# Three attention layers of a gated cross-attention stack: Wo of a quad, its residual add and the split of its next weights stand three to four slots later

## The chip, the cores and the metric

The kernel runs on one core of one Trainium2 chip. The metric is the device time of one execution in microseconds (us). Five engines work side by side, each through its own instructions in order, and wait for one another by semaphores: PE (TensorE, matmul), DVE (VectorE), ACT (ScalarE), POOL (GpSimd) and SP (SyncE, which here only issues DMAs). A granted clock of 1.00 is PE's full 2.4 GHz, 0.50 its lower level of 1.2 GHz.

## The reference, cut to what matters

Four blocks, each an attention and a feed-forward part, update a state x of 2 x 256 rows of 512 numbers. Attention 0 is a quantised product without heads. The change touches attentions 1 to 3, which are in outline:

```
h = layernorm(x)                       # 2 x 256 rows, 512 wide
q = h @ Wq                             # 32 heads (layers 1, 2), 16 heads (layer 3)
k, v = [ctx, h] @ Wk, Wv               # 768 keys in layers 1 and 3; layer 2 takes ctx alone, 512 keys
# layer 1: rms norm of q and k, head size 128; layer 2: rotary q, k and a mask, 128; layer 3: plain, head size 96
o = softmax(q k^T * scale) v           # four query heads share one k and v
x = x + tanh(g) * (concat(o) @ Wo)
```

## The kernel before

One class, `Attention`, writes all three layers (`l1x`, `l2x` and `l3x` in the names; `norm` is layer 1, `rope` layer 2). Everything is float32 data split in a bf16 high and low part, and each product is three matmuls (`three`, L31 to L33: high x high, low x high or high x low, as the operands stand).

**Units, quads, rounds.** A unit u is one query head, one tile of 128 queries and one batch: scores, softmax, transposes. Four units (the four heads of a group) are a quad q = u // 4, two quads a half H = u // 8 (one batch), and two halves a group r of heads, which has its own weights: a round of 16 units. Layers 1 and 2 have 8 rounds (U = 128 units), layer 3 has 4 (U = 64).

**Slots.** The order is written out by hand: every engine runs the same loop over slots s, from -15 to END, and in slot s issues its part of unit s, of older units and of younger ones. PE's slot (`tensor`) is: scores of unit s (`pe_scores`); pieces of the product of probabilities with v for an older quad (`pe_values`, from slot 4q + 12); transposes of new keys or queries (`pe_turn`); pieces of the next half's k, v and q products (`pe_piece`); in the slots 4q + 11 the broadcast of 1/sum (`pe_recip`, L546); then Wo of a quad (`pe_output`), heads 0 and 1 at the end of slot 4q + 15, heads 2 and 3 after the scores of slot 4q + 16, 12 matmuls of 512 columns in all. These go to PSUM bank 5, which in layers 1 and 3 `pe_turn` uses too.

**The path of a quad's output.** PE's last value piece; DVE scales it by 1/sum (`dve_output`, L869, result in `x_normed`, slot 4q + 14 in layers 1 and 3, 4q + 13 in layer 2); ACT makes the high part `oT_hi` (L692, same slot, after its other work); POOL makes the low part `oT_lo` (L922, first in its next slot); PE multiplies with `wo`; DVE adds to x (`dve_add`, L874, slot 4q + 17) and counts `x_done`, for which the next Wo and the next turn in bank 5 wait. `oT` has two buffers by q % 2, so ACT's high part of quad q waits for Wo of quad q - 2 (`wo_made`).

**The softmax path.** Scores; DVE's maximum and bias (L836, L838); ACT's exponential (L672) and high part of the probabilities (L680); POOL's low part (L917), one slot later; DVE's block transposes (L860), two slots after the scores; 16 DMAs of a quad on SP (L1035) to the transposed buffer that `pe_values` reads. Scores of unit u wait in layers 1 and 3 for the exponential of u - 2.

**Weights.** Wo of the next round is loaded to `wo_raw` by a DMA that ACT issues (L1053), split in halves by ACT (`wo_hi`, L713) and POOL (`wo_lo`, L934) in the slots 16r + 13 and 16r + 14 (`split_parts`), and the load for the round after stands in slot 16r + 16. The three splits of the next k, v and q weights (`round_weights`, L705 and L927) stand in the slots 14, 17 and 18 of a round, counted from its slot 0. In layer 1 DVE scales the new keys in slots 0 and 8 of a round (`dve_key_rows`, six `scalar_tensor_tensor` of 128 x 128, L802), and POOL works for it (key scale L940, L942; squares of queries L949; query scale L956).

After a layer's last unit the slots hold only what is left of the last quads; END is U + 18. In the text "slot 15" is the slot 15 of a round, and slots 16 to 19 are slots 0 to 3 of the next.

Of the kernel before, what the change touches and what calls it, by code (L numbers as in the profile page):

```python
# [327 lines left out]
class Attention:  # L328
# [14 lines left out]
    def __init__(self, core, tag, gate, heads, hd, latents, w_qkv, norm=False, rope=False):  # L343
# [8 lines left out]
        self.W = (2 + GROUP) * hd  # L352
        self.KW = 2 * hd
        self.SLOTS = 3 if rope else 2
        self.END = self.U + self.PV + 6

        self.job_pieces = (3, 2, 4, 1, 3, 2, 4, 1) if latents else (3, 3, 2, 0, 3, 3, 2, 0)
        self.block_slots = (1, 3, 5, 6, 8) if latents else (1, 3, 5, 7)
# [122 lines left out]
    def pe_turn(self, pe, H, k, s):  # L481

        c, HD = self.c, self.HD
        n = self.XN * H + k
        bank = self.turn_bank
        self.wait(pe, self.turn_lo, n)
        if not self.rope:
            self.wait(pe, self.x_done, (s - self.PV) // 4)
        rows = self.key_rows[H % len(self.key_rows)]
        if self.rope and k:  # L490
            self.wait(pe, self.q_rows, 2 * H + k)
            for h in range(GROUP):
                last = pe.transpose(c.bank(bank, P, at=h * P), self.query_rows[k - 1][:, h * P:(h + 1) * P], c.ident[:])
        else:
            if k == 0 and (self.norm or self.rope):
                self.wait(pe, self.k_rows, (1 + self.rope) * (H + 1))
            elif k == 0:
                self.wait(pe, self.job_act, self.NBLK * H + self.KVB)
            for i in range(4 * k, min(4 * k + 4, self.KB)):
                last = pe.transpose(c.bank(bank, P, HD, at=(i - 4 * k) * P), rows[:, i, :], c.ident[:])  # L500
            if self.norm and k == 1:
                self.wait(pe, self.q_steps, 2 * H + 2)
                for i in range(2 * GROUP):
                    for part in range(2):
                        last = pe.matmul(c.bank(bank, 1, at=SQ + i), self.q_sq_parts[part][:, i * P:(i + 1) * P],
                                         c.ones16[:, 0:1], start=part == 0, stop=part == 1)
        last.then_inc(self.turn_made, 1)
# [43 lines left out]
    def pe_output(self, pe, q, h, s):  # L551
        c, HD = self.c, self.HD
        if h == 0:
            self.wait(pe, self.o_lo, q + 1)
            self.wait(pe, self.x_done, q)
            if not self.rope:
                self.wait(pe, self.turn_lo, self.turns_by(s))
        if h % 2 == 0:
            self.wait(pe, self.wo_lo, 2 * (q // 4) + h // 2 + 1)
        last = three(pe, c.bank(5), [o[0:HD, h * P:(h + 1) * P] for o in self.oT[q % 2]],  # L560
                     [w[0:HD, h, :] for w in self.wo], h == 0, h == GROUP - 1)
        if h == GROUP - 1:
            last.then_inc(self.wo_made, 1)
# [8 lines left out]
    def tensor(self, pe, ln):  # L572
        first_x = 4 * 2
        for s in range(-self.LEAD, self.END):
            if 0 <= s < self.U:
                self.pe_scores(pe, s)
            if s % 4 == 0:
                for q in self.quad_at(s, self.PV + 4):
                    self.pe_output(pe, q, 2, s)
                    self.pe_output(pe, q, 3, s)  # L580
            else:
                self.pe_value_pieces(pe, s)
            for k, at in enumerate(self.turn_slots):
                for H in self.half_at(s, at):
                    self.pe_turn(pe, H, k, s)
            for p in self.pieces_at(s):
                if p == first_x:
                    ln.tensor_turn(pe)
                    ln.wait_parts(pe)
                self.pe_piece(pe, p)  # L590
            if s % 4 == 0:
                self.pe_value_pieces(pe, s)
            for q in self.quad_at(s, self.PV - 1):
                self.pe_recip(pe, q)
            for q in self.quad_at(s, self.PV + 3):
                self.pe_output(pe, q, 0, s)
                self.pe_output(pe, q, 1, s)

# [117 lines left out]
    def split_parts(self, s):  # L716

        r, at = divmod(s + 18, 16)
        qkv = [(r, {0: 0, 3: 1, 4: 2}[at])] if 1 <= r < self.G and at in (0, 3, 4) else []
        r, at = divmod(s - self.PV - 1, 16)  # L720
        wo = [(r, at)] if 0 <= r < self.G and at in (0, 1) else []
        return qkv, wo

    def act_weights(self, act, s):

        qkv, wo = self.split_parts(s)
        for r, part in qkv:
            self.act_split_qkv(act, r, part)
        for r, part in wo:
            self.act_split_wo(act, r, part)  # L730
        r, at = divmod(s + 12, 16)
        if 1 <= r < self.G - 1 and at == 0:
            self.wait(act, self.qkv_lo, 3 * (r + 1))
            self.load_qkv(act, r + 1)
        r, at = divmod(s - self.PV - 4, 16)
        if 0 <= r < self.G - 1 and at == 0:
            self.wait(act, self.wo_lo, 2 * (r + 1))
            self.load_wo(act, r + 1)
# [138 lines left out]
    def vector(self, dve, ln):  # L877
        ln.vector_norm(dve)
        if self.norm:
            self.wait(dve, self.extra_loaded, 32)  # L880
            dve.scalar_tensor_tensor(self.norm_w[:], self.q_norm[:], float(self.HD) ** 0.5, self.k_norm[:],
                                     ALU.mult, ALU.mult).then_inc(self.setup_done, 1)
        if self.rope:
            self.wait(dve, self.extra_loaded, 16 * 5)
        for s in range(-self.LEAD, self.END):
            if s == self.ln_slot:
                ln.vector_lo(dve)
            if 0 <= s < self.U:
                self.dve_max(dve, s)
            if 0 <= s - 2 < self.U:  # L890
                self.dve_blocks(dve, s - 2)
            for q in self.quad_at(s, 5):
                self.dve_recip(dve, q)
            if self.norm:
                for H in self.half_at(s, 6):
                    self.dve_key_sums(dve, H)
                for H in self.half_at(s, 7):
                    if H == 0:
                        self.wait(dve, self.setup_done, 1)
                    self.dve_key_rows(dve, H)  # L900
            for q in self.quad_at(s, self.PV + self.pv_last):
                self.dve_output(dve, q)
            for q in self.quad_at(s, self.PV + 5):
                self.dve_add(dve, q)
            for k, at in enumerate(self.turn_slots):
                for H in self.half_at(s, at):
                    self.dve_turn(dve, H, k)
            for j, at in enumerate(self.block_slots):
                for H in self.half_at(s, at):
                    self.dve_block(dve, H, j)  # L910
# [990 lines left out]
```

## Time and profile before

| | |
|---|---|
| time, median of 3 runs (lowest to highest) | 1901.1 us (1899.57 to 1902.16) |
| the profiled execution: its own time, its span | 1902.1 us, 1900.2 us |
| mean granted clock | 0.943 |
| busy share of the span | PE 85%, weight loads 51%, DVE 62%, ACT 54%, POOL 62% |
| layer 1: first matmul of the attention, last Wo | about 98 us, 795 us |
| layer 2 | about 917 us, 1436 us |
| layer 3 | about 1475 us, 1795 us |
| Wo matmuls, by layer | 32, 32 and 16 quads of 12 |

The busy time of PE is that of pipelined matmuls. The idle time before an instruction is put down to the engine whose semaphore came last. Some matmul records are missing: where a row names L32 as the first matmul after a wait, the L31 matmul before it has no record, and its time is counted as idle.

### The profile page before, as it was taken

To read this page: it belongs to the slowest core of one execution; us is meant where nothing else is said; L and a number is where in the kernel's file an instruction comes from. 1 tells how busy PE (TensorE), PEld (TensorE's weight loads), DVE (VectorE), ACT (ScalarE), POOL (GpSimd) and SP (SyncE) were. 2 spreads that over 40 slices of the span, in tenths; PEclk is the share of its full clock that TensorE was granted. 3 is DMA by queue.
4 is the path that set the end of the run, shared out by engine and by line. 5 is a ranking of instruction groups with operands and counts; after the bars stand their busy time and mean duration, and the time that the engine had idled before them with its cause. 6 is when DMAs were issued, how large, how long until landed. Compare 5 with 4: busy or idle time off the path is not lost. (4 is left out here: it accounts for less than half of the span.)

```text
span 1900.2 us, 28806 instructions
## 1 busy us (share of the span) xinstructions
PE 1621.5 (85%) x10068; PEld 976.5 (51%) x10200; DVE 1175.9 (62%) x2189; ACT 1035.2 (54%) x1842; POOL 1176.0 (62%) x910
## 2 busy tenths in 40 slices
PE   2788899998989987688889999999976899998658
PEld 0466565565655553334555555555432866664323
DVE  7357667666767766384476666766644575565363
ACT  1247665766666666132276666666641476665151
POOL 6536776667677566225489888888752365665251
PEclk9898999999999989799999999999988999998879
DMA  2214544454453354420234444443341265554420
GB/s 111 105 59 104 136 84 122 105 118 110 101 135 89 78 112 98 114 114 1 95 90 127 128 114 101 111 128 93 90 89 56 67 128 119 113 111 91 100 99 23
DMA packets 245615, 188.51 MB, mean 99 GB/s; under 512 B 23472, under 2 KB 237104, under 8 KB 238304
## 3 DMA queue, kind: packets, MB, share of 16 engines
q1 hardware_dynamic: 241104, 148.40, 33.5%
q10 hardware_dynamic: 4368, 38.28, 5.8%
q8 instruction: 82, 1.34, 0.3%
q14 instruction: 61, 0.50, 0.1%
HBM read 76.48 MB, written 1.05 MB: 41 GB/s over the span
## 5 line engine op out<-in xcount | busy, mean ns | idle before, releaser
L917 POOL TENSOR_TENSOR l1x_probs<-l1x_exp,l1x_probs 128x768 bf16<-128x768 f32 x128 | 233.3, 1828 | 122.8 <-ACT l1x_probs L680 122.7
L672 ACT ACTIVATE l1x_exp<-psum,l1x_exp_bias,l1x_q_scale 128x768 f32<-128x768 f32 x128 | 126.9, 991 | 209.7 <-DVE l1x_exp_bias L838 209.2
L836 DVE TENSOR_REDUCE l1x_score_max<-psum 128x1 f32<-128x768 f32 x128 | 122.0, 953 | 134.5 <-PE psum L33 134.3
L917 POOL TENSOR_TENSOR l2x_probs<-l2x_exp,l2x_probs 128x512 bf16<-128x512 f32 x128 | 162.9, 1279 | 48.5 <-ACT l2x_probs L680 48.4
L31 PE MATMUL psum<-round_weights_hi,context_T_hi 128*128 128x256 bf16 (+1 forms) x640 | 174.5, 273 | 15.6 <-PEq L1483 6.1
L927 POOL TENSOR_TENSOR round_weights_lo<-round_weights,round_weights_hi 128x1024 bf16<-128x1024 f32 (+1 forms) x60 | 124.1, 2073 | 85.0 <-ACT round_weights_hi L705 84.9
L33 PE MATMUL psum<-round_weights_hi,context_T_lo 128*128 128x256 bf16 (+1 forms) x640 | 174.4, 272 | 0.0
L32 PE MATMUL psum<-round_weights_lo,context_T_hi 128*128 128x256 bf16 (+1 forms) x640 | 174.4, 272 | 0.0
L672 ACT ACTIVATE l2x_exp<-l2x_exp,l2x_exp_bias 128x512 f32<-128x512 f32 x128 | 92.2, 721 | 132.8 <-DVE l2x_exp_bias L832 132.3
L917 POOL TENSOR_TENSOR l3x_probs<-l3x_exp,l3x_probs 128x768 bf16<-128x768 f32 x64 | 115.9, 1819 | 66.6 <-ACT l3x_probs L680 66.6
L680 ACT ACTIVATE l1x_probs<-l1x_exp 128x768 bf16<-128x768 f32 x128 | 137.0, 1070 | 0.9
L860 DVE STREAM_TRANSPOSE l1x_prob_blocks<-l1x_probs 128x768 f32<-128x768 f32 x128 | 124.0, 969 | 6.0 <-POOL l1x_probs L917 6.0
L828 DVE CUSTOM_DVE_ANT_0 l2x_exp<-psum,l2x_mask 128x512 f32<-128x512 f32 x128 | 87.8, 686 | 60.8 <-PE psum L33 59.9
L860 DVE STREAM_TRANSPOSE l2x_prob_blocks<-l2x_probs 128x512 f32<-128x512 f32 x128 | 90.5, 707 | 32.3 <-POOL l2x_probs L917 30.9
L841 DVE TENSOR_REDUCE l3x_exp_bias<-psum 128x1 f32<-128x768 f32 x64 | 61.1, 954 | 79.2 <-PE psum L33 79.1
L31 PE MATMUL psum<-x_normed_T_hi,round_weights_hi 128*128 128x256 bf16 (+1 forms) x384 | 104.7, 273 | 2.6 <-DVE l3x_v_lo L769 1.3
L33 PE MATMUL psum<-x_normed_T_hi,round_weights_lo 128*128 128x256 bf16 (+1 forms) x384 | 104.6, 272 | 0.0
L32 PE MATMUL psum<-x_normed_T_lo,round_weights_hi 128*128 128x256 bf16 (+1 forms) x384 | 104.6, 272 | 0.0
L31 PE MATMUL psum<-round_weights_hi,x_normed_T_hi 128*128 128x256 bf16 (+2 forms) x317 | 99.6, 314 | 4.4 <-issue 3.9
L672 ACT ACTIVATE l3x_exp<-psum,l3x_exp_bias 128x768 f32<-128x768 f32 x64 | 57.5, 899 | 81.6 <-DVE l3x_exp_bias L841 77.8
L32 PE MATMUL psum<-round_weights_lo,x_normed_T_hi 128*128 128x256 bf16 (+2 forms) x307 | 95.9, 312 | 6.8 <-DVE x_normed_T_lo L165 5.2
L33 PE MATMUL psum<-round_weights_hi,x_normed_T_lo 128*128 128x256 bf16 (+2 forms) x320 | 100.9, 315 | 0.7
(393 smaller groups left out, 5058.3 us busy)
## 6 DMA issues: line engine op xcount, KB each, us to landing
l1x_pT<-l1x_prob_blocks SPq DMA_DIRECT2D x512, 96.0 KB, 2.3
l2x_pT<-l2x_prob_blocks SPq DMA_DIRECT2D x512, 64.0 KB, 2.0
l3x_pT<-l3x_prob_blocks SPq DMA_DIRECT2D x256, 96.0 KB, 2.3
round_weights<-l_qkv_dram ACTq DMA_DIRECT2D x12, 1536.0 KB, 6.1
l1x_wo_raw<-l_wo_dram ACTq DMA_DIRECT2D x7, 1024.0 KB, 4.8
l2x_wo_raw<-l_wo_dram ACTq DMA_DIRECT2D x7, 1024.0 KB, 5.1
round_weights<-l_qkv_dram SPq DMA_DIRECT2D x4, 1536.0 KB, 10.4
l3f_w_raw<-l_w_dram SPq DMA_DIRECT2D x6, 1024.0 KB, 13.1
```

The costliest lines, as they stand in the source:

```text
L31: pe.matmul(out, lh, rh, start=first, stop=False)
L32: pe.matmul(out, lh, rl, start=False, stop=False)
L33: return pe.matmul(out, ll, rh, start=False, stop=last)
L672: act.activation(E[:], E[:] if self.rope else c.ps[:, lo:hi], ACT.Exp, bias=self.bias[:, i:i + 1], scale=scale, accum_out=self.sums[:, i:i ...
L680: act.activation(high, self.E[u % 3][:], ACT.Copy).then_inc(self.p_hi, 1)
L828: dve.tensor_tensor_reduce(out=self.E[u % 3][:], in0=c.ps[:, lo:hi], in1=self.mask[:, H % 2 * 2 + t, :], scale=1.0, scalar=-3.0e38, op0=AL ...
L836: dve.reduce_max(top, c.ps[:, lo:hi], AX.X).then_inc(self.max_done, 1)
L841: dve.reduce_max(bias, c.ps[:, lo:hi], AX.X, negate=True).then_inc(self.bias_done, 1)
L860: dve.transpose(out=self.blocks[q % 2][:, :, u % 4, :], in_=self.probs[u % 3][:].rearrange("p (j b) -> p j b", b=32)).then_inc(self.p_bloc ...
L917: pool.tensor_tensor(low, self.E[u % 3][:], high, ALU.subtract).then_inc(self.p_lo, 1)
L927: pool.tensor_tensor(self.qkv[1][:, :, cols], self.qkv_raw[:, :, cols], self.qkv[0][:, :, cols], ALU.subtract).then_inc(self.qkv_lo, 1)
```

## The change

The offsets of Wo of a quad on PE (heads 0 and 1 from 4q + 15 to 4q + 19, heads 2 and 3 from 4q + 16 to 4q + 20), of the add on DVE (4q + 17 to 4q + 21), of ACT's load of the next Wo (16r + 16 to 16r + 20) and of the split of Wo on ACT and POOL (16r + 13 and 14 to 16r + 16 and 17) are raised; END goes to U + 22. The count for which a turn in bank 5 waits is lowered by the one quad that is now outstanding, and Wo in layer 1 gets a wait for `q_summed`, DVE's read of the query sums in bank 5 (L814). `dve_output`, `oT_hi` and `oT_lo` stay where they were. No instruction is added or taken out.

```diff
-        self.END = self.U + self.PV + 6
+        self.END = self.U + self.PV + 10
 ...
         if not self.rope:
-            self.wait(pe, self.x_done, (s - self.PV) // 4)
+            self.wait(pe, self.x_done, (s - self.PV - 4) // 4)
 ...
             if not self.rope:
                 self.wait(pe, self.turn_lo, self.turns_by(s))
+            if self.norm:
+                self.wait(pe, self.q_summed, min((s + 2) // 8 + 1, self.H))
 ...
             if s % 4 == 0:
-                for q in self.quad_at(s, self.PV + 4):
+                for q in self.quad_at(s, self.PV + 8):
                     self.pe_output(pe, q, 2, s)
                     self.pe_output(pe, q, 3, s)
 ...
-            for q in self.quad_at(s, self.PV + 3):
+            for q in self.quad_at(s, self.PV + 7):
                 self.pe_output(pe, q, 0, s)
                 self.pe_output(pe, q, 1, s)
 ...
-        r, at = divmod(s - self.PV - 1, 16)
+        r, at = divmod(s - self.PV - 4, 16)
         wo = [(r, at)] if 0 <= r < self.G and at in (0, 1) else []
 ...
-        r, at = divmod(s - self.PV - 4, 16)
+        r, at = divmod(s - self.PV - 8, 16)
         if 0 <= r < self.G - 1 and at == 0:
             self.wait(act, self.wo_lo, 2 * (r + 1))
             self.load_wo(act, r + 1)
 ...
-            for q in self.quad_at(s, self.PV + 5):
+            for q in self.quad_at(s, self.PV + 9):
                 self.dve_add(dve, q)
```

On POOL, layer 1, slots 13 to 19 of the third round, before (`probs` is the softmax low part, one a slot; `wo_lo` the split of Wo; `round_weights_lo` a split of the next k, v and q weights; `oT_lo` the low part of a quad's output):

```order
L917 TENSOR_TENSOR l1x_probs<-l1x_exp,l1x_probs 128x768 x3
L934 TENSOR_TENSOR l1x_wo_lo<-l1x_wo_raw,l1x_wo_hi 128x1024
L917 TENSOR_TENSOR l1x_probs<-l1x_exp,l1x_probs 128x768
L956 TENSOR_TENSOR l1x_q_scale<-l1x_q_mean,minus_half 128x8
L927 TENSOR_TENSOR round_weights_lo<-round_weights,round_weights_hi 128x4x256
L934 TENSOR_TENSOR l1x_wo_lo<-l1x_wo_raw,l1x_wo_hi 128x1024
L922 TENSOR_TENSOR l1x_oT_lo<-x_normed,l1x_oT_hi 128x512
L917 TENSOR_TENSOR l1x_probs<-l1x_exp,l1x_probs 128x768
L940 TENSOR_SCALAR l1x_k_mean<-l1x_k_sums 128x6
L942 TENSOR_TENSOR l1x_k_scale<-l1x_k_mean,minus_half 128x6
```

And the same place of the changed kernel (its lines stand two further down):

```order
L958 TENSOR_TENSOR l1x_q_scale<-l1x_q_mean,minus_half 128x8
L929 TENSOR_TENSOR round_weights_lo<-round_weights,round_weights_hi 128x4x256
L924 TENSOR_TENSOR l1x_oT_lo<-x_normed,l1x_oT_hi 128x512
L919 TENSOR_TENSOR l1x_probs<-l1x_exp,l1x_probs 128x768
L942 TENSOR_SCALAR l1x_k_mean<-l1x_k_sums 128x6
L944 TENSOR_TENSOR l1x_k_scale<-l1x_k_mean,minus_half 128x6
L919 TENSOR_TENSOR l1x_probs<-l1x_exp,l1x_probs 128x768
L951 TENSOR_TENSOR l1x_q_square_lo<-x_normed,l1x_q_square_hi 128x512
L936 TENSOR_TENSOR l1x_wo_lo<-l1x_wo_raw,l1x_wo_hi 128x1024
L919 TENSOR_TENSOR l1x_probs<-l1x_exp,l1x_probs 128x768
L929 TENSOR_TENSOR round_weights_lo<-round_weights,round_weights_hi 128x4x256
L936 TENSOR_TENSOR l1x_wo_lo<-l1x_wo_raw,l1x_wo_hi 128x1024
```

The two splits of Wo have gone from ahead of `oT_lo` and the key scale to behind them, next to the squares and the second weight split.

On PE, layer 1, end of slot 15 of the first round, the two kernels against each other (`exp_recip` is the broadcast of 1/sum, which ends the slot's other work):

```order
 L546 MATMUL psum<-identity_bf,l1x_exp_recip_hi 128x128
 L546 MATMUL psum<-identity_bf,l1x_exp_recip_lo 128x128
-L31 MATMUL psum<-l1x_wo_hi,l1x_oT_hi 128x512
-L32 MATMUL psum<-l1x_wo_lo,l1x_oT_hi 128x512
-L33 MATMUL psum<-l1x_wo_hi,l1x_oT_lo 128x512
```

The first quad has no Wo there any more; from the next quad on, each such place holds the Wo of the quad before. On PE at the end of layer 1, what stood ahead of the last quad's Wo (`oT1`; `pT` with `v3` are its value pieces):

```order
L533 MATMUL psum<-l1x_pT1,l1x_v3_hi 128x512
L534 MATMUL psum<-l1x_pT1,l1x_v3_hi 128x512
L535 MATMUL psum<-l1x_pT1,l1x_v3_lo 128x512
L31 MATMUL psum<-l1x_wo_hi,l1x_oT1_hi 128x512
L32 MATMUL psum<-l1x_wo_lo,l1x_oT1_hi 128x512
L33 MATMUL psum<-l1x_wo_hi,l1x_oT1_lo 128x512
```

And what stands there now:

```order
L31 MATMUL psum<-l1x_wo_hi,l1x_oT0_hi 128x512
L32 MATMUL psum<-l1x_wo_lo,l1x_oT0_hi 128x512
L33 MATMUL psum<-l1x_wo_hi,l1x_oT0_lo 128x512
L31 MATMUL psum<-l1x_wo_hi,l1x_oT1_hi 128x512
L32 MATMUL psum<-l1x_wo_lo,l1x_oT1_hi 128x512
L33 MATMUL psum<-l1x_wo_hi,l1x_oT1_lo 128x512
```

All 12 matmuls of the last quad but one (`oT0`) have moved from ahead of the last value pieces to behind them, so two quads' Wo end the layer in a row.

## Rows read from the trace of the kernel before

**Rows 1.** PE's waits, 190 to 690 us (layer 1): us, times, longest

```profile
PE psum L32 <- POOL l1x_oT_lo L922: 36.2, 12, 3.9
PE psum L32 <- ACT l1x_exp L672: 6.6, 6, 1.1
PE psum L31 <- POOL l1x_oT_lo L922: 3.1, 1, 3.1
```

**Rows 2.** PE's waits, 690 to 800 us (layer 1, end)

```profile
PE psum L31 <- POOL l1x_oT_lo L922: 11.3, 5, 4.0
PE psum L546 <- DVE x_normed L869: 6.8, 6, 1.7
...
PE psum L32 <- POOL l1x_oT_lo L922: 4.2, 2, 2.8
```

**Rows 3.** PE's waits, 990 to 1360 us (layer 2)

```profile
PE psum L31 <- POOL l2x_wo_lo L934: 8.6, 6, 1.9
PE psum L493 <- DVE l2x_kT_lo L810: 4.6, 6, 0.8
```

**Rows 4.** PE's waits, 1360 to 1440 us (layer 2, end)

```profile
PE psum L31 <- POOL l2x_oT_lo L922: 10.0, 6, 2.7
```

**Rows 5.** PE's waits, 1545 to 1700 us (layer 3)

```profile
PE psum L31 <- POOL l3x_oT_lo L922: 3.8, 4, 1.5
```

**Rows 6.** PE's waits, 1700 to 1800 us (layer 3, end)

```profile
PE psum L31 <- POOL l3x_oT_lo L922: 14.6, 7, 4.1
```

**Rows 7.** Windows: length, busy PE, PEld, DVE, ACT, POOL, PE clock, DMA

```profile
190.00:690.00 500.00, 452.13 (x3223) 297.96 (x3272) 341.71 (x600) 330.36 (x562) 338.90 (x216) 0.98 0.47 108
690.00:800.00 110.00, 80.59 (x382) 37.07 (x387) 55.97 (x99) 44.54 (x69) 52.22 (x38) 0.86 0.42 92
990.00:1360.00 370.00, 354.73 (x2094) 200.46 (x2129) 257.11 (x633) 249.16 (x493) 324.61 (x307) 1.00 0.45 112
1360.00:1440.00 80.00, 57.79 (x256) 24.71 (x259) 40.42 (x104) 33.62 (x64) 38.16 (x36) 0.89 0.36 82
1545.00:1700.00 155.00, 151.13 (x1102) 106.73 (x1101) 93.75 (x144) 100.50 (x179) 96.34 (x57) 1.00 0.53 114
1700.00:1800.00 100.00, 75.62 (x338) 36.49 (x336) 45.43 (x75) 39.34 (x64) 42.43 (x34) 0.85 0.42 88
```

**Rows 8.** Timeline, layer 1, slots 14 and 15: start, duration, [idle before]

```profile
438.00 1.04 ACT L713 ACTIVATE l1x_wo_hi<-l1x_wo_raw 128x1024 bf16<-128x1024 f32 x1
...
440.26 2.13 POOL L934 TENSOR_TENSOR l1x_wo_lo<-l1x_wo_raw,l1x_wo_hi 128x1024 bf16<-128x1024 f32 x1
...
442.34 1.17 POOL L922 TENSOR_TENSOR l1x_oT_lo<-x_normed,l1x_oT_hi 128x512 bf16<-128x512 f32 x1
...
443.79 0.38 PE L32 MATMUL psum<-l1x_wo_lo,l1x_oT_hi 128*128 128x512 bf16 x1 [3.38 <-POOL l1x_oT_lo L922]
444.01 0.38 PE L33 MATMUL psum<-l1x_wo_hi,l1x_oT_lo 128*128 128x512 bf16 x1
```

**Rows 9.** Timeline, same round, slots 16 to 19

```profile
448.07 4.71 DVE L802 SCALAR_TENSOR_TENSOR l1x_key_rows<-l1x_k_raw,l1x_k_scale,l1x_norm_w 128x128 f32<-128x128 f32 x6
...
455.16 0.74 DVE L874 SCALAR_TENSOR_TENSOR x_state<-psum,gates,x_state 128x512 f32<-128x512 f32 x1
...
456.01 0.41 PE L500 MATMUL psum<-identity,l1x_key_rows 128*128 128x128 f32 x2
...
466.01 0.40 PE L32 MATMUL psum<-l1x_wo_lo,l1x_oT_hi 128*128 128x512 bf16 x1 [3.71 <-POOL l1x_oT_lo L922]
```

**Rows 10.** Key rows (L802) in two rounds: duration in ns, min/median/max

```profile
L802 DVE SCALAR_TENSOR_TENSOR l1x_key_rows<-l1x_k_raw,l1x_k_scale,l1x_norm_w x6: 340/341/468, 369.1 to 370.6; 128x128 f32<-128x128 f32 x6
...
L802 DVE SCALAR_TENSOR_TENSOR l1x_key_rows<-l1x_k_raw,l1x_k_scale,l1x_norm_w x6: 339/632/1911, 448.1 to 452.4; 128x128 f32<-128x128 f32 x6
```

**Rows 11.** Timeline, layer 1: last quad's Wo and add

```profile
790.57 0.61 PE L31 MATMUL psum<-l1x_wo_hi,l1x_oT_hi 128*128 128x512 bf16 x1 [2.68 <-POOL l1x_oT_lo L922]
...
795.00 0.75 DVE L874 SCALAR_TENSOR_TENSOR x_state<-psum,gates,x_state 128x512 f32<-128x512 f32 x1 [6.39 <-PE psum L33]
```

## Prediction

> **What bounds the kernel now.** I read the windows first [rows 7]. In the steady part of the three attentions PE is the busiest engine: 90%, 96% and 98% of the stretches of layers 1, 2 and 3, with ACT, DVE and POOL at 60 to 70%, but for POOL in layer 2 with 88%. At each layer's end PE falls to 73, 72 and 76%, and no other engine is near full: there a chain of waits sets the time. Then PE's waits, stretch by stretch. Nearly all of PE's idle time in these stretches stands ahead of a Wo matmul and ends with POOL's low part of that same quad's output, or in layer 2 with POOL's second half of the split of Wo. Six of layer 1's are put down to an exponential on ACT; they stand at the same place. In sum 45.9 us in layer 1's steady part [rows 1], 15.5 at its end [rows 2], 8.6 and 10.0 in layer 2 [rows 3, 4], 3.8 and 14.6 in layer 3 [rows 5, 6]: 98.4 us. One of them in detail [rows 8]: ACT splits Wo at 438.00, POOL at 440.26, only then comes `oT_lo` at 442.34, 1.17 us long, and PE starts Wo at 443.79, having idled 3.38. In 20 of these waits (those whose row names L32) the first matmul has no record and counts as idle; it takes the pitch of two, 444.01 - 443.79 = 0.22, so 4.4 us are no wait, and 94.0 are left.
>
> **The change, part by part.** The sum is made against the profiled execution's 1902.1 us, which lies 1.0 above the median of 1901.1.
>
> Wo four slots later on PE. Nothing is added to PE, DVE, ACT, POOL or to SP's queue. What Wo asks for has been ready for some three slots, as `oT_lo` kept its place. Ahead of PE's wait stood the scores, so whoever waits for scores starts earlier by what goes. That is the gain, if nothing else is late next. The sharing of bank 5 keeps its rhythm (add one slot after Wo, turn one slot after that), and `oT` with two buffers still has room: ACT's high part of quad q in slot 4q + 14 waits for Wo of q - 2, now in slot 4q + 12, which PE has passed. The added wait for `q_summed` asks for a 0.15 us step of DVE right behind the `turn_lo` that is waited for anyway: nothing.
>
> The ends of the layers. There is no new weight split there but the last, and PE alternates value pieces and Wo, so a Wo that is ready fills the gap while DVE, ACT and POOL make the next output. I count these waits as gone: 15.5 - 0.4 + 10.0 + 14.6 = 39.7 us. The last quad's own path stays, 2.68 us in layer 1 [rows 11]; but Wo of the quad before, 12 x 0.22 = 2.6 us, now lies in it, and its add (0.75 us and a hand-over of 0.2) must then end before the last Wo starts in the same bank. That is 1.0 us back in each layer, 3.0 in all. The wait before L546 [rows 2] stays: 1/sum and values share a bank. Ends: -36.7.
>
> The split of Wo, layer 1. It leaves POOL's slots 13 and 14 for 16 and 17, and this is where I take gain back. In slot 16 DVE scales keys, six steps. In one round they took 340 to 468 ns each, in another up to 1911, 4.71 us together [rows 9, 10], while POOL ran one step after the other; POOL's probabilities take 1.83. In the slower round DVE got about one step through for each step of POOL. The key scale now comes some 2 us earlier, since POOL's 2.13 of 440.26 is no longer ahead of it; but behind it now stand probabilities, squares, the split of 2.13 and probabilities again. So I expect the six steps to start 2 to 3 us earlier and to end where they did. The add, 455.16 to 455.90, and the turn at 456.01 hang on them [rows 9], and PE comes to this turn without slack: what slot 15 gains is waited for again in slot 18. Then ACT has the second half of the split (1.04, as at 438.00) ahead of an exponential and of the copies that PE's next pieces need: 1 us more in slot 19. What stays of such a round is slot 19's 3.71 - 0.22 [rows 9] less 1, and the 0.9 of slot 27 (6.6 / 6 - 0.22): 3.4 of 7.6. Over the stretch I take half of 41.9: **-21**. Ends far apart: 0, if slot 19 fares like slot 15, and -42, if the keys are not held, as in the round at 369 [rows 10]; I stand in the middle since rounds of both kinds are in the trace. The last round has the same collision in the stretch after 690: 2 us back.
>
> **Weighed against a rule.** The Trainium skill, SBUF — State Buffer, section "SBUF: two separate sides", says that VectorE and GpSimd share a pair of ports under an exclusive lock: a GpSimd instruction and a VectorE one with two SBUF inputs block each other for a whole instruction. It speaks against this change, and the trace agrees (340 ns alone, 1911 beside POOL). By the rule the moved half of 2.13 us holds one key step whole in each of seven rounds, 15 us; without it, by the fast round's rows alone, the time would come out at about 1815.
>
> Layer 2, steady. DVE has no such step with the keys there. The waits of 8.6 us are for the second half of the split itself, and it moves three slots while Wo moves four: one slot more, at most 370 / 6 / 16 = 3.9 us (six waits, one a round of 16 slots, lie in the 370 us), for a wait of 1.4. But POOL is 88% busy, and the halves now stand by a turn of queries and another split. I take 6.5 of the 8.6; ends 0 and 8.6, nearer the upper because one slot is more than twice the wait. The waits for `kT_lo` [rows 3] I leave. Layer 3, steady: 3.0 of 3.8, ends 0 and 3.8. There is no step of keys, and PE at 98% shows that all other engines keep up with it.
>
> The clock. It stood at 0.86, 0.89 and 0.85 in the ends [rows 7]: the last 12 Wo, 790.57 to 795.00, took 4.4 us instead of 2.6 [rows 11], right behind an idle time. Time lost so in the three ends is at most 110 x 0.14 + 80 x 0.11 + 100 x 0.15 = 39 us, part of it idle anyway. Fewer gaps should give some back; I take 6, ends 0 and 20.
>
> ACT's DMA for the next Wo goes four slots later, on a queue with nothing but two such loads a round, and has 12 slots till its use, over 40 us against a few us of transfer: nothing. SP's 16 DMAs of a quad keep their places.
>
> **Sum:** -36.7 - 21 + 2 - 6.5 - 3.0 - 6 = -71.2. 1902.1 - 71.2 = 1830.9, on the median's scale 1829.9: **1830 us**.
>
> **The rivals.**
> (a) All of it comes. Layer 1's turn is not held, as in the fast round: 21 + 2 more, and the clock some more: about 1806. For: DVE is only 68% busy there. Against: PE meets that turn without slack already.
> (b) Only the ends come. In the steady parts the next wait takes all: exponentials for the scores, turns, `job_dve`. 21 + 6.5 + 3.0 - 2 less: about 1859. For: DVE's and ACT's steps in slots 16 to 18 come in dense rows. Against: ACT idles much, and layer 3 runs at 98%.
> (c) It does only in part what it says: Wo of the first quad of each round waits for its moved split as layer 2's does now. In layer 2 the 6.5 stay, in layer 1 slot 19's rest, 7 x 2.5 = 18: about 1855.
> (d) Slower. The two halves, 2 x 2.13 on POOL in each of 20 rounds, fall whole on the path scores, probabilities, transposes: +85, and the steady gain of 28.5 is gone: 1830 + 114 = 1944. It decides where ACT ends the exponential of unit u - 2 after PE reaches the scores of u. In slots 16 to 19 PE has two slots, over 9 us, for a path of about 3 (maximum, bias, exponential), so four or five us of lag must pile up on top of the keys' 4.7.
>
> **How the numbers follow.** The forecast has 0.58, with 1812 to 1850 as its own range; (a) 0.17; (b) 0.17; (c) 0.04; (d) 0.03; no change 0.01. The range takes in the forecast, the nearer half of (a), and (b): 1800 to 1864. A measurement can tell 0.2%, about 4 us, from no change. Faster by more than that are all but (d) and the last: 0.96; within it 0.01; slower 0.03.
>
> **What would show it.** In the new trace: no wait of PE ahead of a Wo for `oT_lo` but one of about 3.5 us before the very last Wo of a layer, put down to DVE's add or to `oT_lo`; PE's waits ahead of L500 in layer 1 grow from next to nothing to 2 to 4 us in each round; the key steps take 6 to 8 us in slot 16; PE's share at the ends rises to 80% and more with a higher clock. I am wrong if Wo waits for `wo_lo`, if PE waits for exponentials, if the key steps still take under 5 us, or if the stretch of layer 1 shrinks by under 10 or over 35 us.

## The result, and the profile after

| | us | ratio to before, 95% interval |
|---|---|---|
| before, median of 4 runs beside the changed kernel | 1901.3 (1899.6 to 1902.2) | |
| changed, median of 4 runs | **1835.3** (1834.2 to 1836.6) | 0.9654 [0.9637, 0.9671] |
| forecast | 1830 (1800 to 1864) | |

The profiled execution of the changed kernel took 1836.3 us, its span is 1834.4, its mean granted clock 0.957 (before 0.943). To see where 65.8 us of span went I cut both traces at the same instructions: PE's first key turn of an attention, its turn of the second and of the last round (or of layer 3's last half), and the first transpose of the layer norm behind the attention.

| stretch | before | changed | difference | forecast |
|---|---|---|---|---|
| up to layer 1's first turn | 118.8 | 117.9 | -0.9 | |
| layer 1 to its last round's turn | 582.1 | 557.8 | -24.3 | -19 (21 - 2.0) |
| layer 1, end | 98.8 | 82.5 | -16.3 | -14.1 (15.1 - 1.0) |
| feed-forward, start of layer 2 | 141.2 | 139.9 | -1.3 | |
| layer 2 to its last round | 368.3 | 365.9 | -2.4 | -6.5 |
| layer 2, end | 130.9 | 128.5 | -2.4 | -9.0 (10.0 - 1.0) |
| between | 53.6 | 53.6 | 0.0 | |
| layer 3 to its end | 208.4 | 207.0 | -1.4 | -3.0 |
| layer 3, end | 96.7 | 80.8 | -15.8 | -13.6 (14.6 - 1.0) |
| behind layer 3 | 101.5 | 100.5 | -1.0 | |

The forecast gave the clock's 6 us to no stretch. It counted the last round's 2 us of held key steps behind 690 us; by this cut they stand ahead of the turn (700.87 us before, 675.70 now), so the table has them there. Windows of the changed kernel in the stretches of [rows 7], same columns:

```profile
185.00:665.00 480.00, 454.84 (x3249) 302.12 (x3298) 368.00 (x606) 331.49 (x565) 339.62 (x218) 0.98 0.49 112
665.00:758.00 93.00, 74.01 (x383) 35.60 (x389) 59.90 (x100) 46.22 (x70) 54.09 (x37) 0.94 0.48 106
945.00:1313.00 368.00, 352.48 (x2083) 199.38 (x2118) 261.76 (x635) 249.44 (x492) 321.00 (x306) 1.00 0.44 111
1313.00:1393.00 80.00, 59.15 (x280) 26.98 (x283) 46.10 (x107) 37.05 (x70) 42.78 (x39) 0.93 0.39 91
1497.00:1652.00 155.00, 151.02 (x1099) 107.45 (x1097) 101.75 (x145) 101.83 (x182) 94.75 (x56) 0.99 0.52 110
1652.00:1734.00 82.00, 65.54 (x343) 33.78 (x340) 47.47 (x73) 39.84 (x62) 43.83 (x33) 0.98 0.54 112
```

PE's share rose to 95% in layer 1 and to 80% at the ends of layers 1 and 3, with clocks of 0.94 and 0.98 where they had been 0.86 and 0.85. Layer 2 hardly moved: 96% and 74%. And DVE is busy 368 us in the 480 of layer 1, for 342 in 500 before (77% for 68%), though it was given no work: something holds its instructions. PE's waits, layer 1, 185 to 665 us and then 665 to 758:

```profile
PE psum L500 <- DVE x_state L876: 15.8, 5, 3.2
PE psum L31 <- DVE l1x_qT_lo L789: 3.0, 1, 3.0
```

```profile
PE psum L546 <- DVE x_normed L871: 9.5, 6, 4.2
PE psum L500 <- DVE x_state L876: 3.5, 1, 3.5
PE psum L31 <- POOL l1x_oT_lo L924: 0.9, 1, 0.9
```

Layer 2, 945 to 1313, and its end to 1393:

```profile
PE psum L493 <- DVE l2x_kT_lo L812: 11.0, 6, 3.0
PE psum L533 <- issue: 2.6, 7, 0.9
```

```profile
PE psum L546 <- DVE x_normed L871: 4.9, 2, 4.0
...
PE psum L493 <- DVE l2x_kT_lo L812: 4.4, 1, 4.4
PE psum L533 <- issue: 3.6, 3, 1.8
PE psum L31 <- issue: 2.4, 2, 1.5
```

Layer 3, 1497 to 1652, and its end to 1734:

```profile
PE psum L31 <- DVE l3x_qT_lo L791: 4.0, 1, 4.0
```

```profile
PE psum L546 <- DVE x_normed L871: 10.7, 6, 4.1
...
PE psum L31 <- POOL l3x_oT_lo L924: 0.9, 1, 0.9
```

The waits ahead of Wo in [rows 1 to 6] are gone, but for one of 0.9 us for `oT_lo` ahead of the last Wo of layers 1 and 3. The largest waits that took their place end with a DVE instruction. One in each of six rounds of layer 1 stands ahead of L500 (19.3 us together), one of 4.0 to 4.2 us ahead of L546 at each end, and layer 2's for `kT_lo` has doubled, from 0.77 to 1.60 us in the rounds of [rows 3]. (The 3.0 in its row is the round ahead of those; there it was 3.6 before the change.) The timeline of the slots 16 to 18 in the round of [rows 9]:

```profile
434.45 1.83 POOL L919 TENSOR_TENSOR l1x_probs<-l1x_exp,l1x_probs 128x768 bf16<-128x768 f32 x1
434.51 7.57 DVE L804 SCALAR_TENSOR_TENSOR l1x_key_rows<-l1x_k_raw,l1x_k_scale,l1x_norm_w 128x128 f32<-128x128 f32 x6 [0.17 <-POOL l1x_k_scale L944]
436.24 1.21 POOL L951 TENSOR_TENSOR l1x_q_square_lo<-x_normed,l1x_q_square_hi 128x512 bf16<-128x512 f32 x1
437.41 2.17 POOL L936 TENSOR_TENSOR l1x_wo_lo<-l1x_wo_raw,l1x_wo_hi 128x1024 bf16<-128x1024 f32 x1
439.54 1.87 POOL L919 TENSOR_TENSOR l1x_probs<-l1x_exp,l1x_probs 128x768 bf16<-128x768 f32 x1
...
444.46 0.74 DVE L876 SCALAR_TENSOR_TENSOR x_state<-psum,gates,x_state 128x512 f32<-128x512 f32 x1
445.30 0.63 PE L500 MATMUL psum<-identity,l1x_key_rows 128*128 128x128 f32 x4 [3.17 <-DVE x_state L876]
```

The key steps now meet the split of Wo (437.41): 7.57 us for the 4.71 of [rows 9]. In slot 16 of the first seven rounds (the eighth has no next keys) they took 1.73 to 4.72 us before, 26.4 together, and 6.19 to 7.57 now, 51.6 together. Behind them stand a maximum, a transpose, the steps of 1/sum and the add, and PE's turn waits for the add. At the end of layer 1 it is the 128x4 steps of 1/sum that stand beside the last split:

```profile
724.53 4.23 POOL L936 TENSOR_TENSOR l1x_wo_lo<-l1x_wo_raw,l1x_wo_hi 128x1024 bf16<-128x1024 f32 x2
725.53 0.13 DVE L850 RECIPROCAL l1x_exp_recip<-l1x_exp_sums 128x4 f32<-128x4 f32 x1
725.70 1.01 DVE L852 CAST l1x_exp_recip_hi<-l1x_exp_recip 128x4 bf16<-128x4 f32 x1
726.75 2.04 DVE L854 TENSOR_TENSOR l1x_exp_recip_lo<-l1x_exp_recip,l1x_exp_recip_hi 128x4 bf16<-128x4 f32 x1
...
729.37 0.67 DVE L871 TENSOR_TENSOR x_normed<-psum,x_normed 128x512 f32<-128x512 f32 x1
730.19 0.22 PE L546 MATMUL psum<-identity_bf,l1x_exp_recip_hi 128*128 128x128 bf16 x1 [4.24 <-DVE x_normed L871]
```

In the round of the lines above, at 444.18, the same cast took 0.17 and the difference 0.16. Here both end when a half of the split ends (about 726.7 and 728.8), the output's scaling is 2.7 us late, and PE waits 4.24.

### The profile page after: what moved, and what is told of

Same layout as the page of the kernel before. It is cut to its first block and busy times, and to the rows that moved or that the text cites. A ratio compares the mean times of both kernels' runs of the same rounds, so it can differ in the third digit from the quotient of the medians.

```text
span 1834.4 us, 28808 instructions
## 1 busy us (share of the span) xinstructions
PE 1597.5 (87%) x10069; PEld 973.7 (53%) x10200; DVE 1222.3 (67%) x2189; ACT 1037.8 (57%) x1842; POOL 1175.7 (64%) x910
## 5 line engine op out<-in xcount | busy, mean ns | idle before, releaser
L919 POOL TENSOR_TENSOR l3x_probs<-l3x_exp,l3x_probs 128x768 bf16<-128x768 f32 x64 | 116.2, 1819 | 51.7 <-ACT l3x_probs L682 51.6
L32 PE MATMUL psum<-round_weights_lo,x_normed_T_hi 128*128 128x256 bf16 (+2 forms) x319 | 100.0, 314 | 7.5 <-DVE x_normed_T_lo L165 5.8
L682 ACT ACTIVATE l2x_probs<-l2x_exp 128x512 bf16<-128x512 f32 x128 | 99.8, 780 | 0.9
## 6 DMA issues: line engine op xcount, KB each, us to landing
round_weights<-l_qkv_dram SPq DMA_DIRECT2D x4, 1536.0 KB, 10.5
```

Of the source, the lines that this page charges most:

```text
L32: pe.matmul(out, lh, rl, start=False, stop=False)
L682: act.activation(high, self.E[u % 3][:], ACT.Copy).then_inc(self.p_hi, 1)
L919: pool.tensor_tensor(low, self.E[u % 3][:], high, ALU.subtract).then_inc(self.p_lo, 1)
```

## Experiments

**Theory:** what is left of the waits comes from DVE steps on SBUF tensors that are held while POOL works beside them, and the moved split is the POOL work in question. **Rivals:** the slots only trade (PE would wait for something else at once); the turn is late for another reason (POOL's key scale, or the add); the ends gain only together with the steady part. All kernels are timed against the kernel before, in five rounds; "changed" is 1835.3.

| kernel | us | ratio to before |
|---|---|---|
| split of Wo in slots 18, 19 | 1911.6 | 1.0051 [1.0038, 1.0065] |
| split of Wo in slots 17, 18 | 1871.5 | 0.9842 [0.9826, 0.9858] |
| changed, key steps with one SBUF tensor | 1837.9 | 0.9664 [0.9651, 0.9677] |
| changed, key steps on ACT | 1799.1 | 0.9464 [0.9451, 0.9477] |
| changed, 1/sum two slots later | 1831.0 | 0.9618 [0.9605, 0.9632] |
| changed, key steps on ACT, 1/sum two slots later | 1783.3 | 0.9375 [0.9363, 0.9388] |
| changed, no split between first and last round | 1810.6 | 0.9524 [0.9506, 0.9542] |
| changed, 1/sum parts on POOL | 1821.7 | 0.9575 [0.9561, 0.9589] |
| changed, key steps on ACT, 1/sum parts on POOL | **1778.5** | 0.9350 [0.9336, 0.9364] |
| before, key steps on ACT | 1879.9 | 0.9878 [0.9864, 0.9891] |
| before, key steps on ACT, 1/sum parts on POOL | 1871.0 | 0.9842 [0.9829, 0.9855] |
| before, Wo later in the last round only | 1882.9 | 0.9902 [0.9886, 0.9919] |

**The split later still.**

In `split_parts`:

```diff
-        r, at = divmod(s - self.PV - 4, 16)
+        r, at = divmod(s - self.PV - 6, 16)
         wo = [(r, at)] if 0 <= r < self.G and at in (0, 1) else []
```

> The split of Wo on ACT and POOL stands in slots 16r + 18 and 16r + 19 instead of 16 and 17, in all three layers; Wo stays where the change put it. Theory (the split beside DVE's steps on two SBUF inputs is what is left): the key steps of slot 16 fall from 7.5 to 4.3 to 4.7 us, PE's six waits ahead of L500 in layer 1 from 3.2 us each to under 0.5, the two small steps of 1/sum in the last quad but two from 1.01 and 2.04 us to 0.17 and 0.16, and PE's waits of 4.2, 4.0 and 4.1 us ahead of 1/sum at the three ends to about 1.3: 6 x 2.8 + 3 x 2.8 = 25 us, so about 1810. Rival (the slots only trade): PE waits for the moved split itself (wo_lo) ahead of the first Wo of each round, or layer 1's round stays at 77.5 us: 1825 to 1835.

Its milder form has 5 for the 6, slots 17 and 18.

> The split of Wo stands in slots 16r + 17 and 16r + 18. Theory: the key steps of slot 16 are free of it as in the kernel with 18 and 19 (6 x 2.8 = 17 us in layer 1), but 1/sum of the last quads stands in slot 17 and still meets one half, so only about half of the 8 us of the ends comes: about 1814. Rival (trade): 1825 to 1835, with PE's waits moved to other instructions.

Both expectations failed: 1911.6 and 1871.5, the first slower than the kernel before. The key steps did get shorter (5.68 us in the round of 434, for 7.57), and from 190 us on PE's longest wait ahead of L500 is 1.7 us. But PE now waits for the split. PE's waits over the whole kernel with the split in 18 and 19:

```profile
PE psum L31 <- POOL l2x_wo_lo L936: 37.8, 14, 4.9
PE psum L32 <- POOL l1x_wo_lo L936: 27.2, 6, 4.9
...
PE psum L31 <- POOL l3x_wo_lo L936: 12.2, 7, 2.6
...
PE psum L31 <- POOL l1x_wo_lo L936: 10.9, 9, 3.0
```

88.1 us, where the changed kernel has none: with the extra waits it is 76 us slower. The rival's mechanism was right and its price far too low: one slot of lead less costs 1871.5 - 1835.3 = 36 us, a second one 40 more. So the change lives on its Wo standing three slots behind the split, and neither of the two later places serves. The lead alone is not shown to be the cause: in slots 17 and 18 the split also comes directly behind the splits of the next k, v and q weights on POOL (457.99 and 460.08 us in the kernel with 17 and 18), and the kernel before had the same lead of two slots (its waits were for `oT_lo`, which POOL made right behind the split).

**Key steps with one SBUF tensor, and on ACT.** The norm weight is a column now, multiplied in by the copies behind PE's turn; the steps multiply by the row's scale alone:

```diff
-            last = dve.scalar_tensor_tensor(self.key_rows[0][:, i, :], self.k_raw[:, i, :], self.k_scale[:, i:i + 1],
-                                            self.norm_w[:], ALU.mult, ALU.mult)
+            last = dve.tensor_scalar(self.key_rows[0][:, i, :], self.k_raw[:, i, :], self.k_scale[:, i:i + 1],
+                                     None, ALU.mult)
...
+            act.activation(high, made, ACT.Identity, scale=self.norm_col[:, 0:1]).then_inc(self.turn_hi, 1)
...
+            last = dve.scalar_tensor_tensor(low, made, self.norm_col[:, 0:1], high, ALU.mult, ALU.subtract)
```

> Layer 1's key steps on DVE take one SBUF tensor (raw keys times the scale of the row); the norm weight is multiplied in after the transpose, in the copies from PSUM that ACT and DVE make anyway. Split as in the changed kernel. Theory in its narrow form (only steps with two SBUF tensors wait for POOL): six steps of about 0.2 us, 1.3 us together in slot 16 and in slot 24, PE's waits ahead of L500 gone: 19 us less and some of slot 24, so about 1814. Wide form (a copy-like step with one SBUF input waits too, as the cast of 1/sum with its 1.01 us did): the steps stay at 4 to 7.5 us together and the time at 1831 to 1837. Rival without ports (the steps are late for another reason, such as POOL's key scale): their sum in slot 16 does not change.

It came out in the wide form: 1837.9, no different from the changed kernel by the intervals, and the steps in the same round:

```profile
433.14 7.21 DVE L809 TENSOR_SCALAR l1x_key_rows<-l1x_k_raw,l1x_k_scale 128x128 f32<-128x128 f32 x6 [0.26 <-POOL l1x_k_scale L959]
```

One SBUF tensor fewer changes nothing: single steps took 273 ns to 2161. The next kernel issues them on ACT (`activation(..., ACT.Copy, scale=k_scale)`) and keeps the rest.

> Layer 1's key steps leave DVE for ACT (six steps of about 0.3 us in the same slot), the norm weight is multiplied in after the transpose. Theory (in both forms): no key step beside POOL waits any more; ACT idles there for over 5 us, so PE's waits ahead of L500 go and nothing takes their place: about 1814, a few us less if slot 24 gains too. Rival (the turn waits for the chain maximum, exponential, and for ACT's own copies): ACT's two extra us land on the exponentials and the time stays at 1830 to 1838.

1799.1, 36 us less than changed where 21 were expected, and all of it in layer 1 (-38.8 us up to the layer norm behind it). The steps on ACT and the steady window of layer 1:

```profile
L693 ACT ACTIVATE l1x_key_rows<-l1x_k_raw,l1x_k_scale 128x128 f32<-128x128 f32 x78 | 24.1, 389 | 0.2
```

```profile
185.00:630.00 445.00, 440.33 (x3222) 295.86 (x3271) 312.70 (x530) 352.32 (x634) 336.47 (x217) 1.00 0.52 121
```

PE is 99% busy at full clock. The six rounds between the turns took 436.6 us for 467.3: 20.2 of the 30.7 us are idle time of PE, in which the changed kernel had its waits ahead of L500 and for `qT_lo`, and 10.5 are busy time, at a clock of 1.00 for 0.98. Another 6.6 us were gained ahead of these rounds and 1.5 at the layer's end. The one-tensor kernel, which has the same detour of the norm weight, shows that the detour itself brings nothing.

**The change without the cost of the split.** The splits of all rounds but the first and the last are left out, with what waits for them:

```diff
-        wo = [(r, at)] if 0 <= r < self.G and at in (0, 1) else []
+        wo = [(r, at)] if r in (0, self.G - 1) and at in (0, 1) else []
```

> The changed kernel without the split of Wo (on ACT and POOL) in all rounds but the first and the last of each layer, so that Wo of the rounds between is multiplied with the first round's weights; the loads stay. Theory (what the split costs where it stands now is DVE's steps beside it): layer 1's key steps of slot 16 take 4.3 to 4.7 us instead of 7.5, PE's waits ahead of L500 fall by 2.8 a round, 6 rounds, and layer 2's 1.60 by 0.8: about 22 us, 1813. Rival (POOL and ACT themselves are the cost, since they have less to do, or another wait takes over at once): under 8 us or over 40 us.

1810.6, 24.7 us less than changed; 22 were expected. The six rounds of layer 1 took 449.9 us for 467.3, 17.4 less, and layer 2 with its end gave 10.4. PE's waits in layer 1, 185 to 650 us:

```profile
PE psum L500 <- issue: 6.8, 7, 1.3
```

The key steps of slot 16 came down less than said, to 5.7 us, since the other POOL steps are still beside them; the waits ahead of L500 fell from 3.2 us to 1.3 and less. ACT's half of the split is gone here too, so this does not separate the two engines.

**The steps of 1/sum.** First two slots later on DVE (`quad_at(s, 5)` to `quad_at(s, 7)`):

> The changed kernel with DVE's three small steps of 1/sum (reciprocal, cast, difference) in slot 4q + 7 instead of 4q + 5, all layers; PE uses them in slot 4q + 11. Theory (at the ends and in layer 2 these small steps stand beside POOL's split of Wo and wait for it): cast and difference fall from 1.01 and 2.04 us to about 0.2 in the last round, PE's waits of 4.2, 4.0 and 4.1 us ahead of L546 shrink by 2.9 each, and in layer 2's steady rounds the wait ahead of L493 for kT_lo falls from 1.60 to about 0.8: 3 x 2.9 + 7 x 0.8 = 14 us, so about 1821. Rival (the output was late for another reason, such as PE's own value pieces): 1833 to 1837, with the 4.2 us waits still there.

1831.0, only 4.3 less. Its profiled execution took 1826.1, the lowest of its four runs, so its trace is read for kinds of waits only. The waits of 4 us ahead of L546 for the output's scaling went (one of 3.7 us for 1/sum itself came in layer 3), as did most of layer 2's for `kT_lo`, but in slot 19 the steps stand beside the probabilities in every quad. 23 casts in layer 1, 190 to 640 us, in the changed kernel and then in this one:

```profile
L852 DVE CAST l1x_exp_recip_hi<-l1x_exp_recip 128x4 bf16<-128x4 f32 x23 | 3.9, 170 | 0.8
```

```profile
L852 DVE CAST l1x_exp_recip_hi<-l1x_exp_recip 128x4 bf16<-128x4 f32 x23 | 19.7, 856 | 0.8
```

So I moved cast and difference to POOL itself, where they stand in line with POOL's other work; DVE keeps the reciprocal:

```diff
+            for q in self.quad_at(s, 7):
+                self.pool_recip(pool, q)
```

> The changed kernel with only the cast and the difference of 1/sum moved to POOL (slot 4q + 7); the key steps stay on DVE. Theory: as with the steps two slots later on DVE, but without their new place beside the probabilities, where they took up to 2 us each: the three ends gain 2.9 each and layer 2 about 6: about 1821. Rival (moving them gains only about 4 us, as in the kernel with the later slot): 1829 to 1833.

1821.7, as expected: 1.5 us less in layer 1, 4.0 in layer 2, 8.7 in layer 3. Layer 1 is a trade: its end took 76.2 us for 82.5, and its six rounds 473.8 for 467.3, so they gave the gain back. PE's idle time in these rounds stayed (25.6 us for 26.0), its busy time grew at a clock of 0.97 for 0.98; why is open.

> The changed kernel with both: layer 1's key steps on ACT, the steps of 1/sum in slot 4q + 7. Theory (both remove DVE steps that stand beside POOL's split, in different places): 1799 less the 14 us of the second alone, about 1785. Rival (the same waits counted twice): 1795 to 1800.

> The changed kernel with layer 1's key steps on ACT and the cast and the difference of 1/sum (128x4 each) on POOL in slot 4q + 7; DVE keeps the reciprocal. Theory (small DVE steps with only SBUF tensors wait for whichever POOL step is running; on POOL itself they cost about 0.2 us each): DVE loses some 28 us of held time in layer 1, 28 in layer 2 and 18 in layer 3, PE's waits ahead of L546 at the ends fall to under 1.5 each and kT_lo in layer 2 to under 0.8: 1799 less 14 to 18, 1781 to 1785. Rival (POOL's four more hundred ns a quad land in layer 2, where POOL is 87% busy): 1790 to 1800.

1783.3 and 1778.5: the two edits more than add up (36 and 13.6 alone, 56.8 together), and POOL pays some 0.4 us a quad. Its own rows in layer 1, 185 to 660 us:

```profile
L947 POOL TENSOR_TENSOR l1x_exp_recip_lo<-l1x_exp_recip,l1x_exp_recip_hi 128x4 bf16<-128x4 f32 x27 | 5.5, 203 | 2.2
L945 POOL CAST l1x_exp_recip_hi<-l1x_exp_recip 128x4 bf16<-128x4 f32 x27 | 5.2, 192 | 0.0
```

**The same edits without the change.**

> The kernel before, its order of Wo and split untouched, with layer 1's key steps on ACT and the norm weight multiplied in after the transpose. It tells whether the 36 us that the same edit gave behind the change were open without it. Theory (ahead of the change the split stood in slots 13 and 14, the key steps were mostly hidden behind PE's waits for oT_lo): a third of it at most, 1888 to 1897. Rival (the two edits are independent): 1901.5 - 36 = 1865.

> The kernel before, its order of Wo and split untouched, with both later edits: layer 1's key steps on ACT, cast and difference of 1/sum on POOL. Behind the change the two took 56.8 us (1835.3 to 1778.5); the key steps alone took 22 us ahead of it. Theory (without the change PE waits for oT_lo, which POOL makes, so DVE's held time is mostly hidden, and POOL's new steps stand ahead of oT_lo in neither case): 1872 to 1879, so that the change is worth about 97 us beside these edits against 66 alone. Rival (independent edits): 1901.9 - 56.8 = 1845.

1879.9 and 1871.0. The first was neither: 22 us, more than my third of 36 and less than 36, so the key steps on DVE already cost time before the change, which I had counted as mostly hidden. It was not at PE's turns: in the six rounds from 213.95 to 700.87 us all of PE's recorded waits stand ahead of Wo. They fell from 42.8 us (36.2 for `oT_lo`, 6.6 put down to the exponential; some 4 of it are missing records) to 27.5, and the rounds from 486.9 to 472.4. So the key steps had delayed work behind them on the way to Wo; which step is not shown. The second fell just under its band. The change is worth 66 us alone, 1879.9 - 1799.1 = 81 beside the key steps on ACT, and 1871.0 - 1778.5 = 92.5 beside both: it gains 26 us more where these DVE steps are out of its way.

**The ends alone.**

`pe_output` and `dve_add` ask `output_at` instead of `quad_at`:

```diff
+    def output_at(self, s, offset):
+
+        return ([q for q in self.quad_at(s, offset) if q < self.Q - 4] +
+                [q for q in self.quad_at(s, offset + 4) if q >= self.Q - 4])
```

> The kernel before, with only the last four quads of each layer getting their Wo and add four slots later; every split stays at its old slots. It measures the part of the gain that the prediction put at the ends by itself. Theory (the prediction's terms for the ends, -36.7, and some 4 us of the clock): about 1861. Since the last split is not beside the steps of 1/sum here, the 3 x 2.9 us that it costs in the changed kernel should be absent: PE's waits ahead of L546 at the ends stay under 2 us. Rival (the ends gain only because the steady part has moved too): 1880 or more.

Missed: 1882.9, a gain of about 19 us for 41. (The profiled execution took 1875.0, the lowest of five.) Its ends, cut as above, are 92.3, 126.3 and 83.9 us long: 6.5, 4.7 and 12.8 less than before. What is left at the end of layer 1, 699.20 to 791.47:

```profile
PE psum L551 <- DVE x_normed L874: 7.5, 6, 2.3
PE psum L31 <- POOL l1x_oT_lo L927: 7.4, 4, 2.6
```

6.5 of the 7.4 us are waits of three quads ahead of the last four. What I counted as the ends' waits belonged in part to quads of the round before, which gain only when the steady part is moved too. The granted clock stands between: 0.88, 0.96 and 0.94 in these three stretches, 0.85, 0.93 and 0.85 before, 0.94, 0.96 and 0.98 in the changed kernel. As expected no wait ahead of L546 of 4 us came up: 2.3, 0.9 and 1.4 at most, with the split at its old slots. And layer 2's end is shorter here (126.3) than in the changed kernel (128.5), though fewer Wo have moved.

## Why the prediction was right, and where it was not

The time, the sign and the chain of reasons for layer 1 held; layer 2's did not, and that the sum came within 6 us is in part luck. Point by point:

- **Wo waits for `oT_lo` no longer**: right. One wait of 0.9 us is left ahead of the last Wo of layers 1 and 3, not the 3.5 foretold, since the 12 Wo of the quad before fill that time; the 1.0 us per layer for its add was not seen.
- **Layer 1, steady, -21 and 2 back in the last round**: -24.3, of which 19.65 in the six rounds and 4.7 ahead of them. The mechanism came as written: key steps 7.57 us (forecast 6 to 8), PE's waits ahead of L500 3.2 us (2 to 4), the add in between. Taking the split away (1810.6) and the steps off DVE (1799.1) show that it is this collision.
- **Ends of layers 1 and 3, -14.1 and -13.6**: -16.3 and -15.8, but by another mixture. Windows of the three ends, before and then changed, in the columns of [rows 7]:

```profile
700.87:799.68 98.81, 71.50 (x335) 32.45 (x341) 46.25 (x83) 39.97 (x61) 45.35 (x32) 0.85 0.43 89
1309.14:1440.07 130.93, 108.38 (x546) 52.56 (x557) 76.37 (x192) 67.57 (x132) 81.59 (x78) 0.93 0.37 83
1702.03:1798.70 96.67, 72.64 (x325) 34.98 (x323) 42.37 (x68) 37.38 (x60) 41.30 (x31) 0.85 0.42 85
```

```profile
675.70:758.20 82.50, 66.88 (x345) 32.06 (x353) 49.59 (x84) 41.16 (x62) 47.49 (x33) 0.94 0.54 119
1264.02:1392.52 128.50, 107.28 (x559) 53.62 (x569) 79.72 (x193) 67.96 (x132) 84.33 (x80) 0.96 0.39 92
1653.11:1733.94 80.83, 64.37 (x338) 33.33 (x337) 46.35 (x69) 38.73 (x61) 43.56 (x32) 0.98 0.54 112
```

  PE's idle time fell by 11.7 and 7.6 us only, since the new 4.2 and 4.1 ahead of L546 had no term. Its busy time fell by 4.6 and 8.3 with no matmul taken out, as the clock rose from 0.85 to 0.94 and 0.98, and that gave the rest.
- **"There is no new weight split there but the last"**, from which I took its cost at the ends as nothing: wrong. That last split stands beside the steps of 1/sum. With these on POOL 13.6 us come back in all.
- **Layer 2, -6.5 and -9.0**: -2.4 and -2.4. This step failed. "DVE has no such step with the keys there" was true and not enough: cast and difference of 1/sum are such steps. In the round of [rows 3] they took 0.42 and 0.65 us, now 1.27 and 1.19, and the wait for `kT_lo`, which I left as it was, grew from 0.77 to 1.60. At its end a wait of 4.0 us ahead of L546 and three of 3.6 together ahead of the value pieces replaced those of [rows 4]. The first is of the kind just named. What the value pieces wait for has no record in this trace and stays open; in the kernels with 1/sum two slots later and with Wo later at the ends only, one such wait there (2.6 and 0.9 us) is put down to the DMAs of the transposed probabilities.
- **Layer 3, steady, -3.0**: -1.4. The waits of [rows 5] went, but one of 4.0 us for `qT_lo` came in the first round, behind a cast of 1/sum that was held for 5.71 us (last section).
- **The clock, -6**: too small. PE's busy time in the three ends fell by 4.6 + 1.1 + 8.3 = 14.0 us. This, layer 1 and 3.2 us in stretches without a forecast made up for layer 2, so the sum's 5 us of error are smaller than its terms'.
- **The rivals**: (a) needed the key steps unheld, they were held. (b), only the ends, is out: the steady part of layer 1 gave as much. (c), Wo waiting for its split, did not come, but the kernels with the split one and two slots later show how near it was: 36 and 76 us. I gave it 0.04 from "one slot more is more than twice the wait"; the chance may have been fair, the price of 25 us was not. (d) did not come.
- **The rule weighed** (the Trainium skill, SBUF — State Buffer, section "SBUF: two separate sides") gave the prediction its estimate of 15 us lost to the moved half in layer 1. The kernel without the splits bears it out: 7.57 - 5.69 = 1.9 us of key steps a round beside the half's 2.17, and 17.4 us in six rounds. Against the kernel before the key steps take 3.6 us longer a round on the mean, since they also start earlier now, right behind POOL's key scale and with all its next steps still to come. The page also names VectorE steps in a two-port mode as takers of the lock. That a held step needn't have two SBUF inputs is what the cast and the one-tensor key steps show here.

## What to carry to other kernels

When an edit moves work on POOL, list what DVE does in its new slots, down to 128x4 steps, and see whose path they are on; a held 0.2 us step costs what POOL needs. A consumer moved later gains only if its producer keeps its lead: one slot decided over 36 us here, in slots where POOL had another weight split to do first. Small DVE steps on SBUF tensors beside a busy POOL were cheaper on ACT, and the smallest ones on POOL itself.

## What the runs showed of the hardware

A DVE step that is held need not get in after one POOL step. Layer 3, first round of the changed kernel:

```profile
1510.15 5.71 DVE L852 CAST l3x_exp_recip_hi<-l3x_exp_recip 128x4 bf16<-128x4 f32 x1
1510.33 1.81 POOL L919 TENSOR_TENSOR l3x_probs<-l3x_exp,l3x_probs 128x768 bf16<-128x768 f32 x1
1512.10 1.65 POOL L929 TENSOR_TENSOR round_weights_lo<-round_weights,round_weights_hi 128x768 bf16<-128x768 f32 x1
1513.71 2.11 POOL L936 TENSOR_TENSOR l3x_wo_lo<-l3x_wo_raw,l3x_wo_hi 96x1024 bf16<-96x1024 f32 x1
...
1518.26 0.26 PE L31 MATMUL psum<-round_weights_hi,context_T_hi 128*128 128x192 bf16 x1 [3.98 <-DVE l3x_qT_lo L791]
```

A cast of four numbers a partition took 5.71 us, past three POOL steps in a row and to the end of the third (1515.82), and PE waited 3.98 us for what stood behind it. Not held beside POOL were reciprocals (0.13 to 0.14 us beside a split), maxima from PSUM (0.94 to 0.96) and block transposes (0.96 to 0.98).
